# Two-GEMM quantized FFN with LoRA on eight cores: fp32r halves, x loaded turned, weight streamed by chunks

### What is the reference?

```python
def cond(x, weight, lora_A, lora_B_w, labeler_index):      # x: (8, 512, 2048) fp32, one batch per core
    result = jnp.einsum('bsd,od->bso', x, weight)           # weight 2048 x 2048
    low = jnp.einsum('bsd,bdr->bsr', x, lora_A[labeler_index])   # R = 32
    return result + jnp.einsum('bsr,or->bso', low, lora_B_w) * 0.5

def ffn(y, weight):                                         # weight 2048 x 2048
    w_int8, w_scale = quantize_sym_int8(weight)             # one scale per row: amax / 127
    y_int8, y_scale = quantize_sym_int8(y)                  # one scale per token
    return matmul(y_int8, w_int8.T) * y_scale * w_scale.T

out = x + ffn(cond(x))
```

### Which lines change?

The first GEMM's halves become fp32r (`F32R`) with no scales at all: ScalarE copies a piece to fp32r, VectorE subtracts that copy from the piece and writes the rest. The host code that arranges the inputs hands over x also turned (`x_turned`, 16 chunks of 128 features by 512 tokens), so nothing is turned on the chip in the first GEMM. The weight comes as 68 parts of 256 KB: for each quarter of 512 output features, 16 chunks of the contraction and one part with the rows of LoRA B. A part is used by all four token tiles, each with a PSUM bank of its own, and y now has tokens on the partitions. So the x halves are TensorE's stationary operand and the weight's halves the moving one; there are three rings (3 raw slots, 5 split slots, 2 sets of four banks). The x chunks are loaded and split among the first 12 parts, and the 48 pieces of the work on w2, with four instructions that take the largest values of y, stand one behind each part from part 13 on. The last five parts are done tile by tile. y is then rounded to int16, turned by 64 transposes and copied back as bf16. w2 is kept in interleaved pairs of chunks: its largest value is taken over pairs, its multiplication writes int16 in place of w2's two rounding passes, ScalarE makes bf16 of it in one pass, and the second GEMM reads it with a step of two elements. The second GEMM begins with two quarters of each tile. The functions `power_scales`, `x_scales`, `w_scales`, `a_scales`, `x_sum`, `w_sum`, `turn_x`, `take_turned`, `turn_tops`, `spread_factors` and `quantise` are gone.

```diff
+    x_turned = nc.dram_tensor("x_turned", [C, P, T], F32, kind="ExternalInput").ap()
     label = nc.dram_tensor("label", [P, 1], I32, kind="ExternalInput").ap()
+    w = nc.dram_tensor("w", [NQ * (C + 1), P, BANK], F32, kind="ExternalInput").ap()
     lora_a = nc.dram_tensor("lora_a", [L * P, C * R], F32, kind="ExternalInput").ap()
...
+    PARTS = C + 1
+    STREAM = NQ * PARTS
+    RAW, SPLIT = 3, 5
...
+    x_by = [1, 2, 3, 5, 6, 8, 9, 11, 12, 14, 15, 16]
+    x_after = [range(0 if i == 0 else x_by[i - 1], x_by[i]) for i in range(len(x_by))]
...
+    pieces = [("top", 0), ("top", 1)]
+    for j in range(0, NB, 2):
+        pieces += [("scale", j), ("mult", j), ("scale", j + 1), ("mult", j + 1)]
+        if j + 2 < NB:
+            pieces += [("top", j + 2), ("top", j + 3)]
+    y_tops_from = 3 * PARTS + SPLIT + 1
+    piece_at = {}
+    at = A_AT + 1
+    for piece in pieces:
+        while y_tops_from <= at < y_tops_from + NT:
+            piece_at[at] = ("y_top", at - y_tops_from)
+            at += 1
+        piece_at[at] = piece
+        at += 1
+    scaled_at = {piece[1]: i for i, piece in piece_at.items() if piece[0] == "mult"}
...
+    out_units = [(q, t) for t in range(NT) for q in range(2)] + [(q, t) for q in range(2, NQ) for t in range(NT)]
...
+        x_split = sb("x_split", [P, NT, 2, C, P], F32R, NT * tile_bytes)
+        y = sb("y", [P, NT, (NQ - 1) * BANK], F32, NT * (NQ - 1) * BANK * 4)
+        quarter_bytes = C * BANK * 2
...
+        w2_ints = sb("w2_ints", [P, NQ, PAIRS, BANK, 2], BF16, NQ * quarter_bytes)
+        w2_raw = sb("w2_raw", [P, 2, PAIRS, P, 2], F32, 2 * C * P * 4)
+        w2_scale = sb("w2_scale", [P, D], F32, D * 4)
+        ring_at = base[0]
+        w_split = sb("w_split", [P, SPLIT, 2, BANK], F32R, SPLIT * 2 * BANK * 4)
+        w_raw = sb("w_raw", [P, RAW, BANK], F32, RAW * BANK * 4)
...
+            def load_w(i):
+                if i >= RAW:
+                    sp.wait_ge(w_low_ready, i - RAW + 1)
+                sp.dma_start(w_raw[:, i % RAW, :], w[i]).then_inc(w_loaded[i % RAW], DMA)
+
+            def load_x(c):
+                sp.dma_start(x_raw[:, c, :], x_turned[c]).then_inc(x_loaded[c], DMA)
...
+            def x_high(c):
+                act.wait_ge(x_loaded[c], DMA)
+                copy(x_split[:, :, 0, c, :], x_raw[:, c, :].rearrange("p (t n) -> p t n", t=NT), ACT.Copy
+                     ).then_inc(x_high_ready, 1)
+
+            def w_high(i):
+                act.wait_ge(w_loaded[i % RAW], DMA * (i // RAW + 1))
+                if i >= SPLIT:
+                    wait_used(act, i - SPLIT)
+                copy(w_split[:, i % SPLIT, 0, :], w_raw[:, i % RAW, :], ACT.Copy).then_inc(w_high_ready, 1)
+
+            def w2_round(j):
+                q, m = divmod(j, PER_Q)
                 act.wait_ge(w2_scaled, j + 1)
...
+                ints = w2_ints[:, q, :, m * P:(m + 1) * P, :]
+                copy(ints, ints.bitcast(I16), ACT.Copy).then_inc(w2_ready, 1)
...
+            def take_y(q, t):
+                act.wait_ge(y_done, q * NT + t + 1)
+                copy(y[:, t, q * BANK:(q + 1) * BANK], y_bank(q, t)[:, :], ACT.Copy).then_inc(y_taken, 1)
...
+            def early_ints(t):
+                act.wait_ge(y_inverse_ready, t + 1)
+                copy(y_whole[t][:, 0:D // 2], y[:, t, 0:D // 2], ACT.Copy, scale=y_inverse[:, t:t + 1]
+                     ).then_inc(y_early_ready, 1)
...
+            def x_low(c):
+                dve.wait_ge(x_high_ready, c + 1)
+                v.tensor_tensor(x_split[:, :, 1, c, :], x_raw[:, c, :].rearrange("p (t n) -> p t n", t=NT),
+                                x_split[:, :, 0, c, :].bitcast(F32), ALU.subtract).then_inc(x_low_ready, 1)
+
+            def w_low(i):
+                dve.wait_ge(w_high_ready, i + 1)
+                if i % PARTS == C:
+                    under = slice(2 * R, P)
+                    high = w_split[under, i % SPLIT, 0, :]
+                    v.tensor_tensor(high, w_raw[under, i % RAW, :], high.bitcast(F32), ALU.subtract
+                                    ).then_inc(w_low_ready, 1)
                 else:
...
+                    v.tensor_tensor(w_split[:, i % SPLIT, 1, :], w_raw[:, i % RAW, :],
+                                    w_split[:, i % SPLIT, 0, :].bitcast(F32), ALU.subtract).then_inc(w_low_ready, 1)
...
+            def w2_top(j):
+                dve.wait_ge(w2_loaded[j % 2], DMA * (j // 2 + 1))
+                if j >= 2:
+                    dve.wait_ge(w2_top_ready, j - 1)
+                v.tensor_reduce(w2_part[:, j % 2, :], w2_raw[:, j % 2, :, :, :].rearrange("p g n i -> p n g i"),
+                                mybir.AxisListType.XY, ALU.max, apply_absolute_value=True).then_inc(w2_part_ready, 1)
...
+            def w2_mult(j):
+                q, m = divmod(j, PER_Q)
...
+                v.tensor_tensor(w2_ints[:, q, :, m * P:(m + 1) * P, :].bitcast(I16), w2_raw[:, j % 2, :, :, :],
+                                w2_inverse[:, :].unsqueeze(1).unsqueeze(3).to_broadcast([P, PAIRS, P, 2]), ALU.mult
+                                ).then_inc(w2_scaled, 1)
...
+            def y_top(t):
+                dve.wait_ge(y_taken, 2 * NT + t + 1)
+                step(v.tensor_reduce(y_part[:, t:t + 1], y[:, t, :], AX_X, ALU.max, apply_absolute_value=True))
...
+                step(v.tensor_reduce(y_last[:, at], y_bank(NQ - 1, t)[:, :], AX_X, ALU.max, apply_absolute_value=True))
...
+            def late_ints(t):
+                inverse = y_inverse[:, t:t + 1]
+                dve.wait_ge(y_inverse_ready, t + 1)
+                v.tensor_scalar(y_whole[t][:, 3 * BANK:D], y_bank(NQ - 1, t)[:, :], inverse, None, ALU.mult
+                                ).then_inc(y_late_ready, 1)
+                v.tensor_scalar(y_whole[t][:, D // 2:3 * BANK], y[:, t, D // 2:3 * BANK], inverse, None, ALU.mult
+                                ).then_inc(y_late_ready, 1)
+
+            def take_late(t):
+                dve.wait_ge(y_late_turned, t + 1)
+                v.tensor_copy(y_turned[t][:, C // 2:C, :].rearrange("p c n -> p (c n)"),
+                              banks[2 * (t % 2) + 1][:, :].bitcast(I16)).then_inc(y_late_taken, 1)
...
+            for i in range(STREAM):
+                w_low(i)
+                if i < len(x_after):
+                    for c in x_after[i]:
+                        x_low(c)
+                if i == A_AT:
+                    a_low()
+                if i in piece_at:
+                    does[piece_at[i][0]](piece_at[i][1])
+                if i == DOWN_AT + SPLIT + 1:
...
+            def products(i, t):
+                q, c = divmod(i, PARTS)
+                bank, s = y_bank(q, t), i % SPLIT
+                if c == C:
+                    return mm(bank[:, :], low_stack[:, t * P:(t + 1) * P], w_split[:, s, 0, :], start=False, stop=True)
+                mm(bank[:, :], x_split[:, t, 0, c, :], w_split[:, s, 0, :], start=c == 0, stop=False)
+                mm(bank[:, :], x_split[:, t, 0, c, :], w_split[:, s, 1, :], start=False, stop=False)
+                return mm(bank[:, :], x_split[:, t, 1, c, :], w_split[:, s, 0, :], start=False, stop=False)
...
+            def part(i):
+                q, c = divmod(i, PARTS)
+                pe.wait_ge(w_low_ready, i + 1)
+                if q == 0 and c < C:
+                    pe.wait_ge(x_low_ready, c + 1)
+                if q == 0 and c == C:
+                    pe.wait_ge(low_stack_ready, 1)
+                for t in range(NT):
+                    if c == 0 and q >= 2:
+                        pe.wait_ge(y_taken, (q - 2) * NT + t + 1)
+                    last = products(i, t)
+                    if c == C:
+                        last.then_inc(y_done, 1)
+                if c < C:
+                    last.then_inc(w_used, 1)
...
+            def last_parts(t):
+                for s in range(together, PARTS):
+                    i = (NQ - 1) * PARTS + s
+                    if t == 0:
+                        pe.wait_ge(w_low_ready, i + 1)
+                    last = products(i, t)
+                last.then_inc(y_done, 1)
...
+            first_part()
+            for i in range(1, (NQ - 1) * PARTS + together):
+                part(i)
+                if i == DOWN_AT:
+                    lora_down()
+                if i == DOWN_AT + 1:
+                    spread_low()
+            last_parts(0)
+            last_parts(1)
+            last_parts(2)
+            turn(0)
+            last_parts(3)
+            turn(1)
+            out_unit(0)
+            turn(2)
+            out_unit(1)
+            turn(3)
...
-                step(copy(w2_raw[:, at, :, :], w2_raw[:, at, :, :], ACT.Copy, bias=ROUND))
-                step.settle()
-                copy(w2_ints[:, q, :, m * P:(m + 1) * P], w2_raw[:, at, :, :], ACT.Copy, bias=-ROUND
-                     ).then_inc(w2_rounded, 1)
...
-            def power_scales(largest, power, unscale, factor, floor):
-
```

(158 more changed lines are left out.)

554 lines of the change are left out of this document (111 added, 443 removed).

### Where does the old version spend its time?

How to read it: one execution, slowest core, us unless ns; L and a number is a source line. 1 busy time by engine, 2 the same in 40 slices (tenths; PEclk the granted TensorE clock), 3 DMA queues, 4 the chain that set the end, 5 groups by cost and what they waited for, 6 DMA issues and landing times.

```text
span 299.2 us, 3593 instructions; the slowest of 8 cores (290.9 to 299.2 us)
## 1 busy us (share of the span) xinstructions
PE 250.7 (84%) x1505; PEld 145.8 (49%) x1505; DVE 242.7 (81%) x238; ACT 155.3 (52%) x132; POOL 32.8 (11%) x48
## 2 busy tenths in 40 slices
PE   0080499899899999999999959964879999999994
PEld 0070389768444444444444423554668744444441
DVE  0760889899599999999999999999989999973333
ACT  1270589773499778877975097695423605000000
POOL 0370223010020103100100001100000000000000
PEclk9996599999999999999999986999699999999998
DMA  5999184007053663673485206524303097131221
GB/s 136 313 327 334 74 284 156 1 2 254 38 184 126 268 231 129 220 289 126 166 289 173 118 14 275 202 90 140 140 3 140 2 322 309 37 140 71 99 77 70
DMA packets 8303, 47.67 MB, mean 159 GB/s; under 512 B 1056, under 2 KB 1056, under 8 KB 3168
## 3 DMA queue, kind: packets, MB, share of 16 engines
q1 hardware_dynamic: 8208, 47.19, 44.6%
q0 software_dynamic: 80, 0.26, 0.3%
HBM read 43.25 MB, written 4.19 MB: 159 GB/s over the span
## 4 chain that ended last, share of the span: by engine, by line
DVE 59%; PE 15%; issue 11%; POOL 7%; ACT 6%; POOLq 0%
DVE w_part L490 19%; PE bank L735 15%; DVE w_raw L501 11%; DVE w_halves L484 9%; DVE w_inverse L498 5%; DVE y_tops L526 5%; POOL w_scale L320 3%; ACT w_halves L368 3%; DVE b_stack L482 2%; DVE y L566 1%; POOL w_all L315 1%; ACT w_halves L362 1%; DVE w_scale L496 1%; POOL w_ints L309 1%; DVE w_ints L463 1%
## 5 line engine op out<-in xcount | busy, mean ns | idle before, releaser
L688 PE MATMUL bank<-x_halves,w_halves 128*128 128x512 f16 (+1 forms) x240 | 83.1, 346 | 11.3 <-DVE w_halves L484 11.3
L689 PE MATMUL bank<-x_halves,w_halves 128*128 128x512 f16 (+1 forms) x240 | 83.0, 346 | 0.0
L690 PE MATMUL bank<-x_halves,w_halves 128*128 128x512 f16 (+1 forms) x240 | 82.8, 345 | 0.0
L490 DVE TENSOR_REDUCE w_part<-w_raw 128x128 f32<-128x2048 f32 x16 | 59.0, 3686 | 0.0
L735 PE MATMUL bank<-w_ints,w_raw 128*128 128x512 bf16 x256 | 55.8, 379 | 0.0
L373 ACT ACTIVATE w_raw<-w_raw 128x2048 f32<-128x2048 f32 x16 | 30.4, 1900 | 21.3 <-DVE w_raw L501 21.3
L688 PEld LDWEIGHTS bank<-x_halves,w_halves 128*128 128x128 f16 x240 | 24.0, 100 | 32.6 <-issue 15.8
L735 PEld LDWEIGHTS bank<-w_ints,w_raw 128*128 128x128 bf16 x256 | 25.0, 98 | 29.6
L501 DVE TENSOR_TENSOR w_raw<-w_raw,w_inverse 128x2048 f32<-128x2048 f32 x16 | 36.7, 2292 | 0.6
L690 PEld LDWEIGHTS bank<-x_halves,w_halves 128*128 128x128 f16 x240 | 24.1, 100 | 19.3 <-issue 1.4
L484 DVE SCALAR_TENSOR_TENSOR w_halves<-w_raw,w_factor,w_halves 128x2048 f16<-128x2048 f32 x14 | 32.9, 2352 | 0.2
(11 more groups left out here) (92 smaller groups left out, 259.5 us busy)
## 6 DMA issues: line engine op xcount, KB each, us to landing
w_raw<-w SPq DMA_DIRECT2D x16, 1024.0 KB, 6.9
w_raw<-w SPq DMA_DIRECT2D x15, 1088.0 KB, 5.3
y<-x SPq DMA_DIRECT2D x4, 1024.0 KB, 14.4
x_halves<-x SPq DMA_DIRECT2D x4, 1024.0 KB, 10.0
out<-w_halves SPq DMA_DIRECT2D x16, 256.0 KB, 2.1
w_ints<-w SPq DMA_DIRECT2D x1, 1088.0 KB, 24.5
labels<-label SPq DMA_DIRECT2D x1, 0.5 KB, 2.9
w_ints<-lora_a,a_row POOLq DMA_INDIRECT x1, 11.0
```

Of the source, the lines that this page charges most:

```text
L490: v.tensor_reduce(w2_part[:, j % 2, :], w2_raw[:, at, :, :].rearrange("p c n -> p n c"), AX_X, ALU.max, apply_absolute_value=True).then_in ...
L688: mm(bank, wh[:, c, :], xh[:, c, :], start=c == 0, stop=False)
L689: mm(bank, wh[:, c, :], xl[:, c, :], start=False, stop=False)
L690: mm(bank, wl[:, c, :], xh[:, c, :], start=False, stop=False)
```

### How fast was the old version?

| what | value |
|---|---|
| time, median of 3 runs | 298.75 us (297.77 to 298.88) |
| profiled execution: span of its slowest core, core 1 | 299.2 us |
| spans of the eight cores in it | 290.9 to 299.2 us |
| mean granted TensorE clock of core 1 | 0.951 |
| TensorE busy | 250.7 us (84%) in 1505 matmul instructions |
| VectorE busy | 242.7 us (81%) |
| ScalarE busy | 155.3 us (52%) |
| GpSimd busy | 32.8 us (11%) |
| DMA | 47.67 MB, 159 GB/s over the span |

### Faster or slower?

The edit saved 6.4% of the run time.

| | before | after |
|---|---|---|
| time, median | 298.81 us (297.77 to 299.12, 4 runs) | 279.62 us (279.31 to 280.23, 4 runs) |
| ratio of the times | | 0.9358, 95% interval 0.9330 to 0.9385 |
| span of the profiled execution, slowest core | 299.2 us | 277.5 us (core 4) |
| first matmul starts on that core | 14.6 us (it turns x) | 4.9 us |
| first product of the first GEMM | 33.8 us | 4.9 us |

The change made the kernel 6.4% faster, and left it slower than the range of 251 to 279 us allows.

The account below looks back on a forecast made before the run. TensorE was taken as the bound, VectorE as the near limit: 230 us of matmuls plus 4 transposes and spread, 10 start, 3 waits, 4 bubbles, 4 finish and 6 clock gave 261 us. Predicted 262 us, range 251 to 279.

Parts of the forecast that it names:

- the one on VectorE: From part 13 on: VectorE 143 us against TensorE's 143; TensorE waits 5 to 10 us unless paired reading shortens the reduction.
- the sum: TensorE's matmuls in both GEMMs: 1,072 (768 products, 48 LoRA, 256 second GEMM) times 0.2146 us, 230 us.
- the 6 us for a lower clock: TensorE over the kernel: 6 us added for stretches at a lower clock.
- the 4 us of bubbles while y is scaled and turned: Where y is scaled and turned: 4 us of bubbles added to TensorE's time.
- Pace of a matmul: First GEMM: fp32r costs TensorE nothing, about 0.21 us per matmul, read from three in a row; 0.2146 us used.
- Start: Kernel start: 10 us allowed until the first matmul.
- VectorE's terms: From part 13: 16 reductions of 3.7 us, 16 multiplications of 2.3, scales 8, y 6, 55 subtractions at 0.6; 143 us.
- The way to a slower kernel: First GEMM: fp32r stream paced by weight loads or reading at about 0.29 us, giving about 318 us; slower given 0.05.

### Why the prediction had the direction right and the time too low

**The measured outcome first.** The kernel went from 298.81 to 279.62 us because TensorE does the first GEMM's products from the start. Its first product begins at 4.9 us; before, TensorE began to turn x at 14.6 us and reached its first product at 33.8. In the first 50 us it is busy 45.1 us where it was busy 22.6, with a recorded clock of 1.00 throughout where it had been granted 0.74 between 25 and 50 us; the second GEMM begins at 213.3 us where it began at 237.6. That is 24 us. The second GEMM gave 2 us back: from its first to its last matmul it is 59.4 us now and was 57.1. This is read from the two traces. No run took back one part of the change by itself, so how the gain divides among x arriving turned, the missing scales and the weight in parts is not shown.

**The forecast was 262 us, and it is 17.6 us short. The step that failed is the one on VectorE, and the order of its work on w2 is worth 15.4 us of it.** The prediction weighed VectorE by busy time alone: 143 us of work against 143 us of TensorE, a wait of 5 to 10 us if the reduction of w2 stays at 3.7 us, and nothing if reading by pairs makes it shorter. It did get shorter, 2.29 us, and yet TensorE waited 11.2 us for weight parts on the slowest core. What was left out is the time between the instructions. w2 has two slots. The multiplication of block j frees one and so starts the load of block j+2, 1 MB, and the reduction of that block stood only two or three pieces later in VectorE's order. The load took about 7 us (a median of 7.3 from issue to landing), and 7.9 us pass in the place shown below; VectorE stood in front of the reduction for 25.8 us in all, and the subtraction of the next weight part, which TensorE needs, stood behind it.

VectorE's timeline at that place (start us, duration, and in brackets the idle time before and what ended it):

```profile
110.92 2.28 DVE L390 TENSOR_TENSOR w_ints<-w_raw,w_inverse 128x2048 int16<-128x2048 f32 x1
...
117.24 0.68 DVE L356 TENSOR_TENSOR w_split<-w_raw,w_split 128x512 fp32r<-128x512 f32 x1
121.13 2.29 DVE L377 TENSOR_REDUCE w_part<-w_raw 128x128 f32<-128x2048 f32 x1 [3.21 <-DMA w_raw<-w]
123.34 0.68 DVE L356 TENSOR_TENSOR w_split<-w_raw,w_split 128x512 fp32r<-128x512 f32 x1
```

and its waits in total (us, number, longest):

```profile
DVE w_part L377 <- DMA w_raw<-w: 25.8, 12, 4.8
```

With five split slots VectorE could be up to five parts ahead, so the first 100 us hardly show this. The parts with the rows of LoRA B (counted from 0, parts 16 and 33) show how the lead went: VectorE's subtraction and TensorE's matmuls of the first, and then of the second.

```profile
47.17 0.69 DVE L353 TENSOR_TENSOR w_split<-w_raw,w_split 64x512 fp32r<-64x512 f32 x1
59.57 1.07 PE L476 MATMUL bank<-w_split,low_stack 128*128 128x512 f32 x4
...
103.97 0.69 DVE L353 TENSOR_TENSOR w_split<-w_raw,w_split 64x512 fp32r<-64x512 f32 x1
104.72 1.20 PE L476 MATMUL bank<-w_split,low_stack 128*128 128x512 f32 x4 [0.56 <-DVE w_split L353]
```

The lead is 11.7 us at the first and 0.1 us at the second. From there on a wait came with each pair of blocks, some 19 us apart, where TensorE needs 72 times 0.227, 16.3 us, for the six parts of a pair; the four waits were 3.08, 0.57, 3.44 and 1.15 us. With the same pieces only put in another order, block by block, so that the reduction is the fourth piece after the multiplication that frees its slot, the kernel took 264.22 us instead of 279.62 (ratio to before 0.8848 against 0.9358). VectorE's wait for loads of w2 went from 25.8 us to none. The same bytes went through the same rings, so neither the DMA's throughput nor the three raw weight slots was the cause.

That the kernel in this order comes close to the 262 us, by 2 us, is in part luck. Its matmuls, 816 at 0.227 us and 256 at 0.226, are 243 us where the sum had 230; in exchange the first began 5 us earlier than allowed, the 6 us for a lower clock and the 4 us of bubbles while y is scaled and turned hardly occurred (the granted clock was 0.998 in the mean on its slowest core, and TensorE had no wait of over 1 us from 50 us on).

**The clock took its share of the gaps.** On core 4 the granted clock, 1.00 up to 125 us, is 0.93 in 125 to 175 us. It fell right behind the gaps of 3.1 and 3.4 us that end at 124.1 and 162.2 us; with the gaps gone it was 1.00 in 50 to 200 us.

```profile
125.00:150.00 25.00, 24.43 (x101) 19.67 (x100) 20.97 (x22) 10.35 (x11) 2.15 (x2) 0.93 0.69 190
150.00:175.00 25.00, 20.79 (x83) 16.39 (x83) 18.76 (x17) 10.57 (x14) 1.78 (x2) 0.93 0.74 209
```

A stretch of 25 us at a mean of 0.93 is 0.07 times 25, 1.75 us, of lost clock, twice.

**Pace of a matmul: the row was misread and the term mis-sized.** The prediction read from three fp32r matmuls in a row, with the next matmul 0.81 us behind the first, that one takes 0.21 us. 0.81 us for three is 0.27 us each; from start to start the trace of the kernel before has 0.34, 0.23 and 0.24 us there, the first after an idle time. In the stream it is 0.227 us, and the second GEMM, with w2 read in every second element, has 0.226 instead of 0.216. At these paces the 1,072 matmuls take 243 us and not 230, 13 us more. It is real work for TensorE, but taking it away alone did not bring the kernel to 262 us: with the halves as consecutive bf16, at 0.216 us per matmul, the kernel took 278.73 us, and the waits for weight parts grew from 11.2 to 17.8 us. Even with w2's work block by block, consecutive halves gave 264.08 us and halves 4 bytes apart 265.44 us, 1.4 us of a possible 8.2. There, by the traces, VectorE was the limit: it began a block of w2 every 8.0 us, and TensorE at 0.216 us needs 7.8 us or less for the parts of a block.

**Start: sized too high.** 10 us were allowed until the first matmul; it came at 4.9. The first ten matmuls ran at about half pace, 0.43 us from start to start (the second four below take 1.71 us until the third four begin), although the profile shows the clock as granted in full.

```profile
4.91 2.05 PE L486 MATMUL bank<-w_split,x_split 128*128 128x512 f32 x4 [4.91 <-ACT x_split L279]
6.75 1.91 PE L489 MATMUL bank<-w_split,x_split 128*128 128x512 f32 x4
8.46 1.50 PE L492 MATMUL bank<-w_split,x_split 128*128 128x512 f32 x4
```

By the Trainium skill, page "TensorE: Matmul & The Clock Gate", section "Wait — 56ns, not 53.3ns?", matmuls of 512 columns are 426.7 ns apart at 1.2 GHz and 215.7 ns at 2.4. The full pace with consecutive elements agrees (0.216 us), and the first ten, 0.43 us apart, fit the slow clock, which the clock's own record does not show.

**VectorE's terms.** The scales were taken as 8 us and are 20: the reciprocal of 128 columns takes 953 ns, 15.2 us for 16, and the scaling before it 4.6. The reductions took 36.6 us where 59 were allowed. Together VectorE had some 10 us less to do than forecast, and TensorE waited for it all the same. On TensorE's side four of the 55 parts hold 4 matmuls and not 12, so at the 0.2146 us of the forecast they are 135 us and not 143; at the measured pace they are 143. Busy time was the wrong thing to look at.

**The way to a slower kernel**, a stream of fp32r matmuls paced at 0.29 us, did not come: the weight load of 190 ns fits under every matmul. What the 4-byte distance costs is 5%, not 35%.

### What carries over to other kernels?

An engine that works in order is not safe because its busy time fits. Ask of each instruction in its order what frees the buffer it needs, how long the load from there takes, and how many instructions stand between; put the consumer of a load behind more work than the load lasts, and check what urgent work stands behind it. And before a faster matmul is bought, look whether TensorE waits: here 5% of pace on 816 matmuls was worth under 1 us while waits of up to 3.4 us, one with each pair of w2 blocks, set the time; and with these gone VectorE's 8.0 us per block hid it again.

### What did the runs show of the hardware?

- The distance between the columns of the moving operand costs pace. 512 columns take 0.216 us with consecutive 2-byte elements and 0.226 to 0.227 us with elements 4 bytes apart, be they fp32r or every second bf16. It held in the first GEMM (bf16 consecutive against bf16 4 bytes apart) and in the second (w2 in rows against pairs). The Trainium skill, page "SBUF — State Buffer", in the section "Door 1: The DMA port swizzle (why `[64,N]` ≈ `[32,N]`)", says that accesses hit full bandwidth while at least two fall in one 16-byte line, so that one can stride for free up to 8 bf16. A step of two bf16 was not quite free here: 5%. The measurement decides.
- VectorE's multiplication of 128x2048 fp32 into int16 takes 2,280 ns when it writes consecutive elements, and 9,351 ns when each next element goes to the other of two rows 1 KB apart.
- VectorE's reduction of 128x2048 takes 3,686 ns when each element read is 512 bytes from the last, and 2,285 ns when they come in pairs of 8 bytes.
- The granted clock in the profile can read 1.00 while matmuls are 0.43 us apart, as the first ten are here.
